# New places for a state-space kernel's side work: u first, z between the convolutions, output projection behind x_proj

## The chip, the cores and the metric

The kernel runs on one core of a Trainium2 chip. The core has five engines with programs of their own: TensorE (PE, matrix products), VectorE (DVE), ScalarE (ACT), GpSimd (POOL) and SyncE (SP, which issues DMAs). Each engine works its program in order; engines wait for one another on semaphores. The metric is the device time of one execution in microseconds, the median of several runs.

## The reference

Two layers are computed: attention with a mixture of experts, then a state-space layer with a second mixture of experts. Only the state-space part of the second layer is touched:

```
def _mamba(x, in_w, conv_w, conv_b, xproj_w, dt_w, dt_b, A_log, D, out_w):
    u, z = jnp.split(jnp.einsum('bld,ed->ble', x, in_w), 2, axis=-1)
    u = silu(causal depthwise convolution of u, 4 taps, + conv_b)
    x_dbl = jnp.einsum('bld,ed->ble', u, xproj_w)
    dt = softplus(x_dbl[..., :16] @ dt_w.T + dt_b)
    Bm, Cm = x_dbl[..., 16:32], x_dbl[..., 32:]
    dA = jnp.exp(dt[..., None] * -jnp.exp(A_log))
    dBu = dt[..., None] * Bm[:, :, None, :] * u[..., None]
    h_t = dA_t * h_(t-1) + dBu_t ;  y_t = sum over states of h_t * C_t
    return jnp.einsum('bld,ed->ble', (y + u * D) * silu(z), out_w)

xn = layernorm(x) * gamma + beta
return x + _mamba(xn, forward weights) + _mamba(xn reversed in time, backward weights) reversed
```

There are 8 batches of 1024 tokens of width 256; u and z have 512 channels, and each channel has 16 states.

## The kernel before

**Tiling.** A batch is worked in four chunks of 512 tokens: s = 0 and 1 run forward, s = 2 and 3 backward. A chunk has 16 groups G of 32 channels with 4 states each on the 128 partitions, times 4 such quads n: 64 steps m = 4G + n. Four groups make one block c of 128 channels (4 blocks). Each engine has a function `main(b, s, m)` for what every step needs, and tables of side work that `beside` emits behind `main` at given steps.

**The main work of a step or a group.** ScalarE makes the exponential of dt*A (L1594) into `ps_e`, a PSUM ring of 4, so it can be four steps ahead of VectorE. VectorE scans h over the 512 tokens (L1721). Ahead of its scans, a group's h is filled with dt*u*B (the B-product): TensorE spreads dt*u of 32 channels over the partitions into the one PSUM tile `ps_r` (L1774, `spread`), and VectorE multiplies by B (L1706) behind the first scan of the group before; of each four groups, the fourth is multiplied on GpSimd (L1548) from rows `dur` that a DMA brings. GpSimd multiplies h by C (L1540, two halves per group). TensorE sums over the states into `ps_y` (L1788, `sum_n`, two groups at a time, with the skip product u*D at L1782 in front of each block). VectorE multiplies the sum by silu(z) (L1746, `gate`, one per block).

**Rings.** h lies in a ring of 6 slots; `SLOTS` says which group of a batch (64 of them) uses which slot, and `freed` which sum must be done before a slot is filled again. Ten groups, 24 to 33, rotate through 5 slots, so that 64 groups come out even. `ps_a`, two PSUM tiles, is shared by all side products in an order that `local_slot` numbers; a product waits until ScalarE (or the add) has taken the one two places before it.

**Side work.** While a chunk is scanned, the next chunk is prepared (tables FRONT, and FRONT0 when it is the first of a batch): u product and copy, convolution (4 taps as matmuls) and copy, Silu, x_proj, dt product, softplus as Abs, Relu, Exp and Ln, then dt = sum and dt*u on GpSimd (L1570, L1572). dt goes to DRAM (`dt_out`) and comes back spread over the partitions (`dt_in`, L1440) because each group of 32 channels is wanted four times; dt*u likewise (`du_in`, L1449). OWN makes z and the gates of the chunk itself, FIN the last gate, the output projection (L1861) and its addition (L1756, L1759) for the chunk before. PREP2 and PREP3 load and normalise the next batch, with statistics on VectorE and GpSimd, NORM normalises the finished one.

Each table gives for each engine the step of its own program. An engine's steps don't come at the same time as another's: ScalarE's are up to four scans ahead of VectorE's, GpSimd's and TensorE's behind. The order on an engine is that of the tables; an operation whose input is late holds all that stand behind it.

## Time and profile before

| | |
|---|---|
| median of 3 runs | 8317.23 us (8283.78 to 8324.22) |
| profiled execution | 8312.88 us, its span 8311.1 us |
| busy in the span | PE 6520.0, DVE 5161.9, ACT 3369.8, POOL 4274.6 us |
| scans (L1721) | first at 2947.4 us, last at 7121.7 us |

Times in rows are microseconds from the span's start. In a row of the timeline the first number is the start, the second the length, then engine, line, operation, output<-input, shapes and how many such operations are merged; the bracket gives the idle time of the engine before it and what ended it.

### The profile page before, as it was taken

What the parts mean: (1) busy time and instruction counts of PE and PEld (TensorE: products, weight loads), DVE (VectorE), ACT (ScalarE), POOL (GpSimd) and SP (SyncE); (2) the same over time, 40 slices, a digit from 0 to 9 for tenths busy, and PEclk for the clock granted to TensorE, in tenths of its full rate; (3) what the DMA queues carried; (4) which work ended last, traced back from release to release, by engine and by line L of the source; (5) the groups of instructions that cost most, each with busy time, mean ns of one, the idle gap of its engine ahead of it and who ended that gap; (6) DMA issues with size and microseconds to landing.
All of it is one profiled execution on the core that took longest, in us unless ns stands there. A gap on an engine that the chain in (4) does not pass through costs nothing. (4 is left out here: it accounts for less than half of the span.)

```text
span 8311.1 us, 93030 instructions
## 1 busy us (share of the span) xinstructions
PE 6520.0 (78%) x25353; PEld 3068.8 (37%) x25353; DVE 5161.9 (62%) x6712; ACT 3369.8 (41%) x5974; POOL 4274.6 (51%) x2638
## 2 busy tenths in 40 slices
PE   7889999877777577777777777777678687669997
PEld 3444444434455322222222222222223222446665
DVE  6666666636411178887888878888888888431113
ACT  2334444442000155555555555556555555211111
POOL 3221222200122277787877778777877788223333
PEclk8999999988778788888888888888888788679999
DMA  4222233313234333333333333332333233222224
GB/s 89 60 54 52 60 63 63 58 52 99 73 91 100 84 86 86 72 88 78 94 78 76 81 84 90 90 75 73 93 75 98 65 89 75 93 57 47 56 58 107
DMA packets 416599, 636.78 MB, mean 77 GB/s; under 512 B 62534, under 2 KB 227718, under 8 KB 413766
## 3 DMA queue, kind: packets, MB, share of 16 engines
q1 hardware_dynamic: 377110, 569.68, 27.7%
q0 software_dynamic: 38960, 60.97, 4.0%
q8 instruction: 219, 3.59, 0.2%
q14 instruction: 310, 2.54, 0.1%
HBM read 489.85 MB, written 147.10 MB: 77 GB/s over the span
## 5 line engine op out<-in xcount | busy, mean ns | idle before, releaser
L1540 POOL TENSOR_TENSOR ss_h<-ss_h,ss_C 128x1024 f32<-128x1024 f32 x1024 | 2404.0, 2369 | 602.4 <-ACT ss_hs L1605 252.1
L1594 ACT ACTIVATE ss_ps_e<-ss_dtr,ss_A 128x512 f32<-128x512 f32 x2048 | 1375.0, 688 | 831.2 <-DVE ss_h L1721 523.9
L1721 DVE TENSOR_TENSOR_SCAN ss_h<-ss_ps_e,ss_hs,ss_h 128x512 f32<-128x512 f32 x1024 | 1250.8, 1269 | 266.7 <-ACT ss_ps_e L1594 264.6
L1721 DVE TENSOR_TENSOR_SCAN ss_h<-ss_ps_e,ss_h 128x512 f32<-128x512 f32 x1024 | 1186.2, 1206 | 283.5 <-ACT ss_ps_e L1594 282.0
L403 ACT ACTIVATE at_pt<-at_psT 128x512 f32<-128x512 f32 (+3 forms) x1536 | 711.8, 490 | 1063.0 <-PE at_psT L575 798.4
L1774 PE MATMUL ss_ps_r<-ss_dtu,ss_rep 128*128 128x512 f32 x768 | 537.2, 788 | 750.1 <-DVE ss_h L1706 540.8
L1788 PE MATMUL ss_ps_y<-ss_h,ss_sel 128*32 128x512 f32 x4096 | 993.1, 627 | 12.7 <-POOL ss_h L1540 12.4
L1706 DVE TENSOR_TENSOR ss_h<-ss_ps_r,ss_B 128x2048 f32<-128x2048 f32 x384 | 871.0, 2268 | 133.2 <-PE ss_ps_r L1774 68.0
L457 DVE TENSOR_REDUCE at_mx<-at_ring 128x1 f32<-128x512 f32 (+3 forms) x1536 | 783.7, 552 | 210.4 <-PE at_ring L548 128.7
L1548 POOL TENSOR_TENSOR ss_h<-ss_dur,ss_B 128x1024 f32<-128x1024 f32 x256 | 598.1, 2359 | 241.7 <-PE ss_ps_y L1788 235.8
L545 PE MATMUL at_ring<-at_Ks,at_Qs 96*128 96x512 bf16 (+3 forms) x1536 | 516.6, 351 | 62.9 <-DVE at_mx L457 52.4
L572 PE MATMUL at_psT<-at_Qs,at_Ks 99*128 99x512 bf16 (+3 forms) x1536 | 526.1, 346 | 46.7 <-ACT at_pt L403 21.0
L1774 PEld LDWEIGHTS ss_ps_r<-ss_dtu,ss_rep 128*128 128x128 f32 x768 | 146.0, 226 | 1080.9 <-DVE ss_h L1706 738.7
L1788 PEld LDWEIGHTS ss_ps_y<-ss_h,ss_sel 128*32 128x32 f32 x4096 | 223.4, 115 | 782.6 <-issue 672.0
L2172 POOL DMA_INDIRECT acc<-ce_yb,ce_idx x128 | 202.4, 1581 | 534.6 <-DVE ce_yb L2251 515.1
L2231 ACT ACTIVATE ce_hT<-ce_ps_h 128x512 f32<-128x512 f32 x256 | 152.9, 597 | 769.7 <-PE ce_ps_h L2207 769.7
L1835 PE MATMUL ss_ps_a<-ss_upad,ss_convd 128*128 128x512 f32 x1024 | 458.2, 595 | 0.0
L2219 PE MATMUL ce_ps_y<-ce_w,ce_hT 128*128 128x256 f32 x2048 | 451.5, 381 | 1.4 <-ACT ce_hT L2231 1.4
L2207 PE MATMUL ce_ps_h<-ce_xT,ce_w 128*128 128x512 f32 x1024 | 446.7, 594 | 0.0
L1825 PE MATMUL ss_ps_a<-ss_xnT,ss_inwz 128*128 128x512 f32 x512 | 298.1, 725 | 148.7 <-ACT ss_sz L1653 148.7
L2219 PEld LDWEIGHTS ce_ps_y<-ce_w,ce_hT 128*128 128x128 f32 x2048 | 387.7, 191 | 56.6 <-ACT ce_hT L2231 3.0
L572 PEld LDWEIGHTS at_psT<-at_Qs,at_Ks 99*128 99x128 bf16 x1536 | 151.3, 99 | 504.9 <-ACT at_pt L403 347.3
(240 smaller groups left out, 9184.3 us busy)
## 6 DMA issues: line engine op xcount, KB each, us to landing
ss_dtr<-ss_scr_dt SPq DMA_DIRECT2D x512, 256.0 KB, 4.8
ss_B<-ss_scr SPq DMA_DIRECT2D x128, 256.0 KB, 5.0
ss_scr_dt<-ss_upad SPq DMA_DIRECT2D x128, 256.0 KB, 2.0
ss_dur<-ss_scr_du SPq DMA_DIRECT2D x512, 64.0 KB
ss_C<-ss_scr SPq DMA_DIRECT2D x256, 128.0 KB, 6.0
at_scr<-at_parts SPq DMA_DIRECT2D x32, 768.0 KB, 3.9
at_Qs<-at_scr SPq DMA_DIRECT2D x192, 128.0 KB, 4.8
at_Ks<-at_scr SPq DMA_DIRECT2D x192, 128.0 KB, 7.0
```

The lines of the kernel that those rows point to most:

```text
L403: nc.scalar.activation(pt[:, o // 4 % PTB, h, 0:hi - lo], psT[:, o % STB, 0:hi - lo], ACT.Exp, scale=HD ** -0.5).then_inc(exp_done, 1)
L457: nc.vector.tensor_reduce(mx[:, h, qt, ck:ck + 1], R[:, 0:w], AX, ALU.max).then_inc(ring_free, 1)
L545: last = nc.tensor.matmul(R[:, 0:hi - lo], Qs[0:KS, c, h, P * qt:P * qt + P], Ks[0:KS, c, h, lo:hi], start=True, stop=not diagonal)
L572: last = nc.tensor.matmul(psT[:, bank, 0:hi - lo], Ks[0:KM, c, 4 * g + h, P * j:P * j + P], Qs[0:KM, c, 4 * g + h, lo:hi], start=True, sto ...
L1540: nc.gpsimd.tensor_tensor(x, x, C4[:, 2 * half:2 * half + 2], ALU.mult).then_inc(S["g_ok"], 1)
L1548: nc.gpsimd.tensor_tensor(h[:, ring(s, G), 2 * half:2 * half + 2], dur[:, :].unsqueeze(1).broadcast_to([P, 2, CW]), B4[:, s % 2, 2 * half: ...
L1594: nc.scalar.activation(ps_e[:, m % E], dtr[:, k % 2, G % GB], ACT.Exp, scale=A[:, d, G, n:n + 1]).then_inc(S["exp_ok"], 1)
L1706: nc.vector.tensor_tensor(h[:, ring(s, G)], ps_r[:, :].unsqueeze(1).broadcast_to([P, QN, CW]), B4[:, s % 2], ALU.mult).then_inc(S["bu_ok"], 1)
L1721: nc.vector.tensor_tensor_scan(x, ps_e[:, m % E], x, hs[:, G, n:n + 1] if s % CH else 0.0, ALU.mult, ALU.add).then_inc(S["h_ok"], 1)
L1774: nc.tensor.matmul(ps_r[:, :], rep[:, g, :], dtu[:, s % 2, c], start=True, stop=True).then_inc(S["rep_full"], 1)
L1788: last = nc.tensor.matmul(ps_y[rows, :], sel[:, :], h[:, ring(s, g), n], start=False, stop=(n == QN - 1))
L2219: last = nc.tensor.matmul(ps_y[:, half, D * j:D * j + D], hT[:, q % 2, c, tok:tok + P], w2[:, e, c, :], start=(c == 0), stop=(c == FC - 1))
```

## The change

The steps in the tables are new, the ring's slots and the order in `ps_a` follow, and the buffer of y changes:

- **Tables.** u is made at TensorE's steps 0 to 6 instead of 12 to 18 and copied at ScalarE's 6 to 12; convolutions at 9 to 20, z at 11 to 22 between them; x_proj at 27; the output projection at 29 and 34 instead of 19 and 21; dt products at 36 to 42, dt*u on GpSimd from 45 instead of 48. `dt_in` stands at SP's step 52, ahead of the second `dt_out`. The last chunk of a batch has tables of its own (OWN3, FIN3, FRONT0): its preparation of the next batch's first chunk comes later than before, with softplus at 61 and 63 and dt*u from 57. The second statistics of the next batch move from s = 3 to the end of s = 2.
- **TensorE's `main`.** A spread is issued at the third step of a group instead of the first, a sum one step later.
- **Slots.** The groups that reuse a slot after five groups lie in s = 3.
- **y.** The gate writes into `dtu` instead of `u`, and the projection reads it there. Waits go along: u's copy waits for dt*u of the chunk before, the convolution's copy for its sums and dt*u, the dt copy for the projection two chunks back, the gate for the store of dt*u. The wait for the adds moves from `conv` to `dt`.

```
-SLOTS = [g % 6 for g in range(24)] + [g % 5 for g in range(10)] + [g % 6 for g in range(30)]
+SLOTS = [g % 6 for g in range(48)] + [int(slot) for slot in "0213405234012345"]
...
-        FIN = {"vector": {8: [("gate", 3)], **each("add", 22, 25)},
-               "tensor": each("out", 19, 21)}
-        OWN = {"tensor": each("z", 4, 6, 9, 11),
-               "scalar": {**each("z", 9, 10, 13, 14), 16: [("zsilu",)]},
-               "vector": {24 + 16 * k: [("gate", k)] for k in range(3)}}
-        NORM = {"vector": {27: [("out_stat",)]}, "gpsimd": {32: [("out_stat",)]},
+        FIN = {"vector": {10: [("gate", 3)], **each("add", 33, 38)},
+               "tensor": each("out", 29, 34)}
+        FIN3 = {"vector": {10: [("gate", 3)], **each("add", 47, 50)},
+                "tensor": each("out", 44, 46)}
+        OWN = {"tensor": each("z", 11, 14, 19, 22),
+               "scalar": {**each("z", 17, 20, 25, 31), 32: [("zsilu",)]},
+               "vector": {31: [("gate", 0)], 42: [("gate", 1)], 58: [("gate", 2)]}}
+        OWN3 = {"tensor": each("z", 9, 10, 11, 13),
+                "scalar": {**each("z", 15, 16, 18, 19), 21: [("zsilu",)]},
+                "vector": {26: [("gate", 0)], 42: [("gate", 1)], 58: [("gate", 2)]}}
+        NORM = {"vector": {39: [("out_stat",)]}, "gpsimd": {36: [("out_stat",)]},
...
-        PREP2 = {"sync": {29: [("y_load",)]}, "vector": {38: [("in_stat", 0)]}, "gpsimd": {39: [("in_stat", 0)]},
+        PREP2 = {"sync": {40: [("y_load",)]}, "vector": {46: [("in_stat", 0)], 61: [("in_stat", 1)]},
+                 "gpsimd": {43: [("in_stat", 0)], 58: [("in_stat", 1)]},
                  "scalar": each("in_norm0", *range(54, 54 + TT))}
-        PREP3 = {"vector": {1: [("in_stat", 1)]}, "gpsimd": {1: [("in_stat", 1)]},
-                 "tensor": each("xnT", 12, 13, 14, 15),
-                 "scalar": {**{m: [("in_norm1", c) for c in cs] for m, cs in {5: (0, 1), 6: (2, 3), 7: (4, 5), 8: (6, 7)}.items()},
-                            **each("xnT", 15, 17, 18, 19)}}
-        CHAIN = {"sync": {39: [("bc",)], **{50 + 4 * c: [("dt_out", c)] for c in range(3)}, 62: [("dt_out", 3)],
-                          55: [("dt_in", 0)], 61: [("du_in", 0)]},
-                 "tensor": {**each("conv", 23, 25, 27, 29), 36: [("xproj",)], **each("dt", 40, 41, 43, 45)},
-                 "scalar": {**each("conv", 26, 28, 30, 32), 33: [("silu",)], 38: [("xproj",)], 39: [("halo",)],
-                            **each("dt", 43, 44, 46, 48), 49: [("softplus", 0)], 51: [("softplus", 1)]},
-                 "gpsimd": {48 + 4 * c: [("dtu", c)] for c in range(IC)}}
-        FRONT = {**CHAIN, "tensor": {**each("u", 12, 14, 16, 18), **CHAIN["tensor"]},
-                 "scalar": {**each("u", 15, 17, 19, 21), **CHAIN["scalar"]}}
-        FRONT0 = {**CHAIN, "tensor": {**each("u", 16, 17, 18, 20), **CHAIN["tensor"]},
-                  "scalar": {**each("u", 20, 21, 22, 23), **CHAIN["scalar"]}}
-        WEIGHTS = {"sync": {32: [("weights",)]}}
+        PREP3 = {"tensor": each("xnT", 14, 15, 17, 18),
+                 "scalar": {**each("in_norm1", *range(4, 4 + TT)), **each("xnT", 19, 20, 22, 23)}}
+        FRONT = {"sync": {35: [("bc",)], **each("dt_out", 50, 54, 58, 62), 52: [("dt_in", 0)], 56: [("du_in", 0)]},
+                 "tensor": {**each("u", 0, 2, 4, 6), **each("conv", 9, 12, 17, 20), 27: [("xproj",)],
+                            **each("dt", 36, 37, 41, 42)},
+                 "scalar": {**each("u", 6, 8, 10, 12), **each("conv", 16, 19, 23, 27), 28: [("silu",)], 34: [("xproj",)],
+                            35: [("halo",)], **each("dt", 42, 43, 47, 48), 49: [("softplus", 0)], 51: [("softplus", 1)]},
+                 "gpsimd": each("dtu", 45, 49, 53, 57)}
+        FRONT0 = {"sync": {48: [("bc",)], **each("dt_out", 57, 60, 62, 63), 58: [("dt_in", 0)], 61: [("du_in", 0)]},
+                  "tensor": {**each("u", 19, 20, 21, 22), **each("conv", 25, 27, 29, 33), 42: [("xproj",)],
+                             **each("dt", 49, 50, 52, 54)},
+                  "scalar": {**each("u", 24, 25, 26, 27), **each("conv", 32, 34, 36, 40), 41: [("silu",)], 48: [("xproj",)],
+                             49: [("halo",)], **each("dt", 55, 56, 58, 60), 61: [("softplus", 0)], 63: [("softplus", 1)]},
+                  "gpsimd": each("dtu", 57, 59, 61, 63)}
+        WEIGHTS = {"sync": {38: [("weights",)]}}
...
                     elif kind == "u":
                         need(act, dt_out[op[1]], 16 * q)
+                        need(act, S["dtu_ok"], IC * (q - 1) + op[1] + 1)
...
                     elif kind == "conv":
                         c = op[1]
-                        need(act, S["o_full"], 2 * (q - 1))
+                        need(act, S["sum_ok"], GN // 2 * (q - 1))
+                        need(act, S["dtu_ok"], IC * (q - 1))
...
                         c = op[1]
-                        need(act, S["bu_ok"], product(b, s - 1, 0))
+                        need(act, S["o_full"], 2 * (q - 1))
...
+                        dve.wait_ge(du_out[k], 16 * q + 16)
                         dve.wait_ge(S["sum_ok"], GN // 2 * q + 2 * k + 2)
-                        y = u[:, p, k] if d == 0 else u[:, p, k, ::-1]
+                        y = dtu[:, p, k] if d == 0 else dtu[:, p, k, ::-1]
...
                 def main(b, s, m):
-                    ahead, behind = shifted(b, s, m, 2 * QN), shifted(b, s, m, -14)
-                    if m % QN == 0 and ahead and (m // QN + 2) % GB != GB - 1:
+                    ahead, behind = shifted(b, s, m, 2 * QN), shifted(b, s, m, -15)
+                    if m % QN == 2 and ahead and (m // QN + 2) % GB != GB - 1:
                         spread(ahead[0], ahead[1], ahead[2] // QN)
-                    if m % (2 * QN) == 6 and behind:
+                    if m % (2 * QN) == 7 and behind:
                         sum_n(behind[0], behind[1], behind[2] // QN)
...
                     elif kind == "conv":
...
-                        if c < 2:
-                            need(pe, S["o_free"], 2 * (q - 2) + c + 1)
...
                     elif kind == "dt":
...
+                        if c < 2:
+                            need(pe, S["o_free"], 2 * (q - 2) + c + 1)
```

`local_slot` and `out_slot` number the tiles of `ps_a` in the new order: u 0 to 3, then a convolution and a z in turn, x_proj, the two output tiles and dt.

## Rows read from the trace of the kernel before

**Rows 1.** Stretches of the fifth batch, its four chunks summed: us, then engines' busy us.

```profile
sum 528.60, PE 396.67 PEld 141.12 DVE 432.64 ACT 294.26 POOL 417.10; mean PE 99.17 PEld 35.28 DVE 108.16 ACT 73.57 POOL 104.27
```

**Rows 2.** What VectorE waited for over the stage, 2947 to 7125: us, times, longest.

```profile
DVE ss_h L1721 <- ACT ss_ps_e L1594: 546.5, 268, 8.5
DVE ss_u L1746 <- PE ss_ps_y L1788: 93.3, 30, 5.5
DVE ss_h L1706 <- PE ss_ps_y L1788: 65.2, 16, 7.0
DVE ss_x L1759 <- PE ss_ps_a L1861: 25.0, 7, 3.6
```

**Rows 3.** The same of ScalarE.

```profile
ACT ss_u L1650 <- PE ss_ps_a L1835: 459.0, 124, 9.3
ACT ss_ps_e L1594 <- DMA ss_dtr<-ss_scr_dt: 298.0, 32, 14.0
```

**Rows 4.** Timeline of ScalarE in s1 of that batch.

```profile
5229.89 0.69 ACT L1650 ACTIVATE ss_u<-ss_ps_a,ss_cb 128x512 f32<-128x512 f32 x1 [8.04 <-PE ss_ps_a L1835]
...
5243.20 1.28 ACT L1661 ACT_TABLE_LOAD   x1
5244.50 1.91 ACT L1661 ACTIVATE ss_u<-ss_u 128x2048 f32<-128x2048 f32 x1
```

**Rows 5.** Timeline of VectorE, s1 and the first scan of s2.

```profile
5178.44 1.28 DVE L1721 TENSOR_TENSOR_SCAN ss_h<-ss_ps_e,ss_hs,ss_h 128x512 f32<-128x512 f32 x1 [3.07 <-ACT ss_ps_e L1594]
...
5248.44 3.63 DVE L1721 TENSOR_TENSOR_SCAN ss_h<-ss_ps_e,ss_hs,ss_h 128x512 f32<-128x512 f32 x3 [3.69 <-ACT ss_ps_e L1594]
...
5277.91 2.29 DVE L1706 TENSOR_TENSOR ss_h<-ss_ps_r,ss_B 128x2048 f32<-128x2048 f32 x1 [6.74 <-PE ss_ps_y L1788]
...
5309.19 1.22 DVE L1721 TENSOR_TENSOR_SCAN ss_h<-ss_ps_e,ss_h 128x512 f32<-128x512 f32 x1 [6.36 <-ACT ss_ps_e L1594]
```

**Rows 6.** Timeline of SP late in s1.

```profile
5293.25 0.35 SPq L1503 DMA_DIRECT2D ss_scr_dt<-ss_upad  x1
...
5300.08 0.34 SPq L1503 DMA_DIRECT2D ss_scr_dt<-ss_upad  x1
...
5301.76 1.74 SPq L1440 DMA_DIRECT2D ss_dtr<-ss_scr_dt  x4
```

**Rows 7.** Timeline of VectorE early in s3.

```profile
5462.83 1.28 DVE L1721 TENSOR_TENSOR_SCAN ss_h<-ss_ps_e,ss_hs,ss_h 128x512 f32<-128x512 f32 x1 [8.20 <-ACT ss_ps_e L1594]
```

**Rows 8.** Timeline of GpSimd late in s1.

```profile
5285.18 4.65 POOL L1548 TENSOR_TENSOR ss_h<-ss_dur,ss_B 128x1024 f32<-128x1024 f32 x2 [12.76 <-PE ss_ps_y L1788]
...
5292.09 1.08 POOL L1570 TENSOR_TENSOR ss_upad<-ss_upad,ss_dtu 128x512 f32<-128x512 f32 x1
```

**Rows 9.** Timeline of TensorE in s1.

```profile
5212.16 3.60 PE L1825 MATMUL ss_ps_a<-ss_xnT,ss_inwu 128*128 128x512 f32 x8
5215.60 7.07 PE L1861 MATMUL ss_ps_a<-ss_outw,ss_u 128*128 128x256 f32 x32
5222.60 3.63 PE L1788 MATMUL ss_ps_y<-ss_h,ss_sel 128*32 128x512 f32 x16
5226.15 3.70 PE L1835 MATMUL ss_ps_a<-ss_upad,ss_convd 128*128 128x512 f32 x8
5229.69 1.02 PE L1774 MATMUL ss_ps_r<-ss_dtu,ss_rep 128*128 128x512 f32 x2
...
5266.51 2.08 PE L1774 MATMUL ss_ps_r<-ss_dtu,ss_rep 128*128 128x512 f32 x2 [4.68 <-DVE ss_h L1706]
```

**Rows 10.** DMA issues of the page: KB each, us to landing.

```profile
ss_scr_dt<-ss_upad SPq DMA_DIRECT2D x128, 256.0 KB, 2.0
```

**Rows 11.** Stretches of s1, TensorE: us, busy us, granted clock, DMA share, GB/s.

```profile
5178.00:5200.00 22.00, 16.59 (x44) 0.87 0.76 183
5200.00:5256.00 56.00, 55.21 (x173) 0.99 0.25 58
...
5289.00:5303.00 14.00, 5.72 (x6) 0.52 0.15 50
```

18 lines of the change are left out of this document (11 added, 7 removed).

## The prediction

> **What bounds the kernel now.** I read the stretches of one batch first [rows 1]. The changed stage runs from 2947 to about 7125 us: 8 batches of 4 chunks (I call them s0 to s3) of 64 steps. The fifth batch takes 528.6 us; VectorE is busy 432.6 of it, GpSimd 417.1, TensorE 396.7, ScalarE 294.3. No engine is full. VectorE is the nearest to it and does the scans, one per step, so a batch can't fall below 433 without other work, and GpSimd stands 16 behind. The room is VectorE's idle time, 96 us a batch.
>
> Second view: what VectorE waits for over the stage [rows 2]. 546.5 us go to the exponentials of ScalarE, 68 a batch; 93.3 to the partial sums that a gate reads, 12 a batch; 65.2 to a free slot of the ring of h, 8 a batch; 25.0 to the output projection, 3 a batch. Yet ScalarE is far from full. So, third, what ScalarE waits for [rows 3]: 459.0 us for the convolution's result, 298.0 for the dt rows. Its program is in order: while it stands at a convolution that TensorE has not finished, the exponentials behind it stand too. The timeline shows it: it stands 8.04 us at the first convolution of a chunk, is then without its lead of four exponentials, and pays a table load of 1.28, a Silu of 1.91 and a second load in the open [rows 4]; VectorE loses 3.69 at the scan behind that [rows 5]. The same place comes once in every chunk.
>
> Two other waits have causes of their own. At a chunk's first step VectorE stood 6.36 us, and 3.07 at that of the chunk before [rows 5]: the load of dt was issued at 5301.76, behind the store of the second piece of dt (5300.08), though the first had been stored from 5293.25 on [rows 6]; SP's program puts the load at step 55, behind the second store at 54. And in s3 ScalarE stops for statistics placed late; VectorE loses 8.20 there [rows 7]. The ring's 6.74 comes in s1 [rows 5], where ten groups rotate through five slots and GpSimd stands 12.76 for a later sum [rows 8].
>
> **The change, part by part, per batch.** Sums are VectorE's time against the profiled execution, 8312.9 us around its 8311.1 span; the median of the runs shown is 4 us higher.
>
> *Leads (ScalarE 6 or 7 steps behind TensorE instead of 3).* The exponentials' 68 us divide into some 15.5 at the first steps (6.36 in s2, near 3.07 in the other three), 8 at the statistics and 44.5 inside the chunks. With six steps, some 10 us, between a result's place on TensorE and on ScalarE, of which four are ScalarE's lead and two TensorE's own time, the 44.5 should go; if TensorE is later than that they stay. What hides ScalarE's Silu then is its lead: from the end of scan 23 it needs exponential 27, a copy, exponential 28, and 4.5 for Silu and loads, 7.1 with the next exponential, while VectorE takes five scans at 1.18 (3.63 for three that overlap) and one product at 2.2 [rows 5], 8.1. The Silu of z, now at step 32, is as tight. I leave 3 us a batch for both: minus 41.
>
> *dt chain, s0 to s2.* The load stands at SP's step 52, ahead of the second store, and GpSimd's dt*u three steps earlier. GpSimd will stand a few us at step 45 for the logarithm, which ScalarE still ends behind its step 51; in s1 it stood 12.76 there before [rows 8]. The load is issued over 5 us earlier. The first-step waits of s1 to s3 go: minus 12.5. Behind the moved load SP has the du load at 56 and three stores; they only follow GpSimd's pace, and the C load behind them at the next chunk's start gains, as the last dt*u is three places further from the end.
>
> *dt chain, s3 into the next batch.* Here it moves the other way: the logarithm from step 51 to 63, dt*u from 48 to 57. From the end of scan 59: an exponential, a load and the logarithm 3.8, add and multiply on GpSimd 1.1 each [rows 8], the spread matmul 1.0 [rows 9]: the B-product of step 60 starts at 7.0 instead of 1.2. Then the store 2.0 [rows 10] and 7.4 from the load's issue (5301.76) to the scan (5309.19) [rows 5, 6]: 14.3, where VectorE would be at 12.7. With ScalarE's dt pieces crowded ahead, some 9 us, against 3 now: plus 6.
>
> *Statistics into s2* (steps 46 and 61), the same instructions: minus 8. Their cover is that GpSimd reaches its step 58 about 7 us into s3, while VectorE has exponentials up to step 4, 10 us; without it some of the 8 stays. y_load goes from SP's step 29 to 40 and now stands behind the second add at step 38; some 12 us are left to step 46, which I take as enough.
>
> *Slots.* The five-slot stretch leaves s1 and s2 and goes to s3, as eight reuses at a distance of five groups: minus 8. In s3 the sum that frees such a slot stands only one step ahead of the product that wants it. At group 5 VectorE arrives 27 us into the chunk; GpSimd ends the chunk before some 12 us into s3, then makes a B pair, 4.65 [rows 8], and four C-products of the same size each half of that, 26, and the sum and its skip product take 4.5 more: 4 late. At group 9 TensorE, with all of xnT, z, u and two convolutions ahead, ends the sum 5 late, and at group 13, behind both output products, 3.5: plus 12.
>
> *Gates and adds* come 2 to 25 steps later: minus 15, with 6 left at the gate of step 26 in s3, whose sum stands behind the four u products: minus 9. y goes into dtu instead of u, so u is freed by the sums and not by the projection; the added waits (u on dt*u of the chunk before, conv on its sums, the gate on the du store) are over long before. The o_free wait moves from conv to dt on TensorE: dt 1 at step 37 stands until the add at VectorE's step 38, behind it the sum that gate 1 reads at 42. That fits within tenths; I take 0, and 4 if TensorE runs at its lower clock.
>
> *TensorE's order: where the change costs.* A pair of u products is 3.60, a pair-sum 3.63, a convolution 3.70, a spread 1.02 [rows 9]; back to back they overlap by 0.1 to 0.2. The two output products, 7.07, leave the front for steps 29 and 34, where the wait for xproj's bank and the adds have room; four z, 7, are spread between the convolutions. u now leads the chunk, and u 2 and u 3 need a PSUM bank that ScalarE frees at its steps 6 and 8, which is 9.4 us after the chunk starts. Behind u 3 stand, up to the spread of group 6 at step 18, two sums, three convolutions, two z and three spreads, 27 us and 1 for a bank: 37. VectorE wants that spread after scan 20: 21 scans at 1.18, four products at 2.2, a gate 0.6: 34.2. It is 2.5 late, in s0 to s2. GpSimd's last C-product comes up to 14 us into the chunk and holds the sum of step 7: 1.5 more at group 4. For spread 2, which the old order had ahead of a chunk's first products and which now follows u 0 and the sum of step 63, I have bounds alone: nothing, or the 6 that it costs if both run at twice their time, as a spread of 2.08 and not 1.02 shows [rows 9]. I take 1.5, nearer the first, since a stall there also lets GpSimd catch up. 5.5 a chunk in three chunks: plus 16.5.
>
> On TensorE's clock: 0.99 was granted where it had work without a break, 0.52 late in a chunk, where it mostly stood [rows 11]. The Trainium skill ("TensorE: Matmul & The Clock Gate", section "Loop structure matters more than you think") says that the clock stays up where the loop keeps matmuls dense and falls over long waits. By that rule this change, which thins the second half of a chunk, starts each chunk at the lower level; the 1.5 would be 6 and the sum behind it longer too; that is the half-eaten case below. The trace agrees as far as the order before goes.
>
> Sum per batch: minus 41, 12.5, 8, 8 and 9, plus 6, 12 and 16.5: minus 44. Eight batches: 352 us, 8312.9 to about **7960**.
>
> **The rivals.** *Deeper gain (0.17).* s3's ring and spreads don't fall behind: of the 34.5 new us 10 stay. Minus 68 a batch, 7770. For it: TensorE stands idle for a quarter of the batch [rows 1]. Against: s3 keeps norm, xnT, z, u and convolutions in 40 steps.
>
> *Half of it eaten (0.22).* The chunks start at the lower clock: spread 2 costs 6 and the sum of step 7 another 3.6 in each of s0 to s2, and gate 1 4: some 9 more a chunk after what overlaps. Minus 17 a batch, 8175. For it: the 0.52 of the old order ahead of a chunk's start [rows 11].
>
> *Slower (0.07).* The clock stays low up to the sum of step 15. TensorE's front work to there, 27 us, takes 54, and VectorE waits 27 in each of s0 to s2: plus 81, and 18 for the dt chain and the slots, against 78.5 saved, or 8 x 20.5 on top of 8312.9: 8480. It decides from about 20 us lost per front. Against: the 22 us after a chunk's start were granted 0.87 and the next 56 us 0.99 [rows 11].
>
> *The waits only change names (0.06).* ScalarE's places don't match its true lead, and each wait comes back one operation later: 8310.
>
> **How the numbers follow.** Forecast 0.48, with 7880 to 8050 as its own range. For eight in ten I take in the deeper case nearly whole and the half-eaten one: 7780 to 8180. What a measurement of this kernel can tell from no change is about 0.5%. Faster 0.87, same 0.06, slower 0.07.
>
> **What would show it.** Right: the convolution's 459 us of ScalarE gone below 100; VectorE's ring waits only in s3; first-step waits only at s0, with a new wait of some 6 at step 60 of s3; a new wait for the spread's PSUM tile of 30 us or more in all; chunk lengths near 117, 112, 123 and 132. Wrong: if VectorE's largest wait is still for the exponentials inside the chunks, the leads don't hold; if the granted clock at a chunk's start is 0.5 for ten us or more, the half-eaten case holds.

## The result, and the profile after

The changed kernel takes 7982.4 us (median of 4 runs, 7978.0 to 7987.6) against 8320.7 for the kernel before (4 runs beside them): a ratio of 0.9593, 95% interval 0.9571 to 0.9614. That is 338 us faster; the forecast was 352 us and 7960.

Lines have moved: the exponential is L1604 now (before L1594), the scan L1733 (L1721), the B-product L1718 (L1706), the gate L1759 (L1746), the spread L1787 (L1774), the skip product L1795 (L1782), the sum L1801 (L1788), the convolution L1846 on TensorE (L1835) and its copy L1662 on ScalarE (L1650), the products of u and z L1838 (L1825).

First the stretches of the fifth batch of the changed kernel, a row for each chunk s0 to s3: length, then the engines' busy us, the granted clock of TensorE, the DMA share and GB/s.

```profile
4880.31:4991.35 111.04, 93.57 (x264) 32.72 (x258) 105.09 (x98) 77.59 (x137) 94.85 (x49) 0.90 0.40 99
4991.35:5105.01 113.66, 96.48 (x273) 33.86 (x272) 105.59 (x83) 69.96 (x97) 102.88 (x50) 0.89 0.39 93
5105.01:5225.61 120.60, 99.77 (x287) 34.59 (x288) 110.81 (x116) 76.44 (x135) 107.34 (x54) 0.88 0.41 108
5225.61:5368.24 142.63, 103.89 (x288) 37.20 (x284) 106.34 (x83) 74.67 (x108) 109.94 (x55) 0.81 0.25 64
sum 487.93, PE 393.71 PEld 138.36 DVE 427.83 ACT 298.65 POOL 415.01; mean PE 98.43 PEld 34.59 DVE 106.96 ACT 74.66 POOL 103.75
```

The same view of the kernel before, whose sum is [rows 1]:

```profile
5054.25:5178.41 124.16, 95.90 (x270) 34.07 (x268) 105.71 (x98) 75.06 (x135) 103.60 (x53) 0.86 0.36 88
5178.41:5309.16 130.75, 100.43 (x280) 35.10 (x276) 106.34 (x82) 69.12 (x99) 101.75 (x49) 0.86 0.33 79
5309.16:5439.53 130.37, 96.65 (x270) 34.56 (x272) 110.17 (x99) 74.96 (x136) 106.86 (x53) 0.83 0.39 100
5439.53:5582.89 143.36, 103.73 (x290) 37.39 (x288) 110.44 (x98) 75.16 (x112) 104.93 (x53) 0.81 0.28 66
```

The busy times hardly differ; what went is idle time. s0, s1 and s2 are 13, 17 and 10 us shorter, and VectorE is idle for only 6, 8 and 10 us in them. s3 is as long as before: what it lost in old stalls it got back in new ones. Over the stage, first scan to last, the profiled executions differ by 310.9 us (4174.3 before, 3863.4 after). The first scan also comes 13.7 us earlier, but that is no work of the change: in the profiles of its variants below it comes anywhere from 2935.3 to 2963.3.

What VectorE waits for in the stage, to be read against [rows 2] (us, times, longest):

```profile
DVE ss_h L1718 <- PE ss_ps_r L1787: 157.4, 70, 7.6
DVE ss_h L1718 <- PE ss_ps_y L1801: 115.6, 25, 6.5
DVE ss_dtu L1759 <- PE ss_ps_y L1801: 92.9, 31, 4.6
DVE ss_h L1733 <- ACT ss_ps_e L1604: 56.6, 38, 4.1
DVE ss_dtu L1759 <- ACT ss_sz L1669: 36.4, 24, 1.7
```

And ScalarE, against [rows 3]:

```profile
ACT ss_ps_e L1604 <- DVE ss_h L1733: 1227.5, 1045, 9.3
ACT L1604 <- DMA ss_dtr<-ss_scr_dt: 64.9, 6, 11.2
ACT ss_u L1662 <- PE ss_ps_a L1846: 60.3, 24, 2.8
```

The convolution's 459.0 are 60.3, the dt rows' 298.0 are 74.1 (64.9 on the table load's row, 9.2 on the exponential's own), and ScalarE's largest wait is now for VectorE: it leads. VectorE's wait for exponentials fell from 546.5 to 56.6. Three of the other waits grew: the ring from 65.2 to 115.6, the spread's tile to 157.4, and the gate's wait for silu(z) to 36.4.

Where they lie, VectorE's timeline, first the four stalls of s1 and then the larger ones of s3 (start, length, the operation behind the stall; the bracket has the idle time ahead of it and what ended it):

```profile
5012.71 2.29 DVE L1718 TENSOR_TENSOR ss_h<-ss_ps_r,ss_B 128x2048 f32<-128x2048 f32 x1 [1.00 <-PE ss_ps_r L1787]
...
5029.34 2.29 DVE L1718 TENSOR_TENSOR ss_h<-ss_ps_r,ss_B 128x2048 f32<-128x2048 f32 x1 [2.73 <-PE ss_ps_r L1787]
...
5048.10 0.69 DVE L1759 TENSOR_TENSOR ss_dtu<-ss_ps_y,ss_sz 128x512 f32<-128x512 f32 x1 [1.32 <-ACT ss_sz L1669]
...
5070.34 0.69 DVE L1759 TENSOR_TENSOR ss_dtu<-ss_ps_y,ss_sz 128x512 f32<-128x512 f32 x1 [3.02 <-PE ss_ps_y L1801]
...
5257.01 2.29 DVE L1718 TENSOR_TENSOR ss_h<-ss_ps_r,ss_B 128x2048 f32<-128x2048 f32 x1 [4.14 <-PE ss_ps_y L1801]
...
5273.68 1.28 DVE L1733 TENSOR_TENSOR_SCAN ss_h<-ss_ps_e,ss_hs,ss_h 128x512 f32<-128x512 f32 x1 [2.76 <-ACT ss_ps_e L1604]
...
5281.71 0.69 DVE L1759 TENSOR_TENSOR ss_dtu<-ss_ps_y,ss_sz 128x512 f32<-128x512 f32 x1 [4.43 <-PE ss_ps_y L1801]
...
5298.35 2.29 DVE L1718 TENSOR_TENSOR ss_h<-ss_ps_r,ss_B 128x2048 f32<-128x2048 f32 x1 [5.06 <-PE ss_ps_y L1801]
...
5331.34 2.29 DVE L1718 TENSOR_TENSOR ss_h<-ss_ps_r,ss_B 128x2048 f32<-128x2048 f32 x1 [4.91 <-PE ss_ps_y L1801]
...
5360.37 2.29 DVE L1718 TENSOR_TENSOR ss_h<-ss_ps_r,ss_B 128x2048 f32<-128x2048 f32 x1 [7.61 <-PE ss_ps_r L1787]
...
5368.26 1.22 DVE L1733 TENSOR_TENSOR_SCAN ss_h<-ss_ps_e,ss_h 128x512 f32<-128x512 f32 x1 [2.05 <-ACT ss_ps_e L1604]
```

In s1 these are all the stalls there are, 8 us, at steps 12, 20, 31 and 42. In s3 the ring stops VectorE at steps 16, 32 and 48, the exponential at 25 and the gate at 26, and the spread that opens the next batch at step 60; its 34 us are as much as before (33).

Last, TensorE around the start of s1 (us, busy us, granted clock, DMA share, GB/s), in two answers of the same view:

```profile
4983.00:4990.00 7.00, 1.86 (x2) 0.53 0.29 84
```

```profile
4991.30:5001.30 10.00, 10.00 (x29) 0.88 0.23 79
5001.30:5013.30 12.00, 11.93 (x36) 1.00 1.05 238
```

At 4983 TensorE stood most of the time and was granted 0.53, near the lower of its two levels, 1.2 GHz. From the chunk's start on it worked without a break, and the clock rose: the first ten us had 0.88, the next twelve 1.00.

### The profile page after: what moved, and what is told of

The parts are those of the page before. It is cut to its first block and busy times, and to the rows that moved or that the text cites. A ratio compares the mean times of both kernels' runs of the same rounds, so it can differ in the third digit from the quotient of the medians.

```text
span 7985.8 us, 93210 instructions
## 1 busy us (share of the span) xinstructions
PE 6486.5 (81%) x25353; PEld 3052.7 (38%) x25353; DVE 5124.5 (64%) x6712; ACT 3404.3 (43%) x5974; POOL 4257.4 (53%) x2638
## 5 line engine op out<-in xcount | busy, mean ns | idle before, releaser
L1604 ACT ACTIVATE ss_ps_e<-ss_dtr,ss_A 128x512 f32<-128x512 f32 x2048 | 1393.3, 687 | 1254.4 <-DVE ss_h L1733 1227.5
L1733 DVE TENSOR_TENSOR_SCAN ss_h<-ss_ps_e,ss_hs,ss_h 128x512 f32<-128x512 f32 x1024 | 1235.8, 1265 | 35.4 <-ACT ss_ps_e L1604 35.4
L1733 DVE TENSOR_TENSOR_SCAN ss_h<-ss_ps_e,ss_h 128x512 f32<-128x512 f32 x1024 | 1174.2, 1204 | 21.2 <-ACT ss_ps_e L1604 21.2
L1801 PE MATMUL ss_ps_y<-ss_h,ss_sel 128*32 128x512 f32 x4096 | 1056.2, 660 | 93.8 <-POOL ss_h L1550 93.4
L1718 DVE TENSOR_TENSOR ss_h<-ss_ps_r,ss_B 128x2048 f32<-128x2048 f32 x384 | 873.1, 2274 | 334.5 <-PE ss_ps_r L1787 218.9
L1787 PE MATMUL ss_ps_r<-ss_dtu,ss_rep 128*128 128x512 f32 x768 | 499.3, 737 | 470.8 <-DVE ss_h L1718 401.7
L1801 PEld LDWEIGHTS ss_ps_y<-ss_h,ss_sel 128*32 128x32 f32 x4096 | 229.6, 119 | 941.1 <-issue 681.8
L1846 PE MATMUL ss_ps_a<-ss_upad,ss_convd 128*128 128x512 f32 x1024 | 466.2, 599 | 3.4 <-ACT ss_upad L1657 2.4
L1787 PEld LDWEIGHTS ss_ps_r<-ss_dtu,ss_rep 128*128 128x128 f32 x768 | 144.9, 216 | 743.3 <-DVE ss_h L1718 509.0
```

The source lines that it names most:

```text
L1604: nc.scalar.activation(ps_e[:, m % E], dtr[:, k % 2, G % GB], ACT.Exp, scale=A[:, d, G, n:n + 1]).then_inc(S["exp_ok"], 1)
L1718: nc.vector.tensor_tensor(h[:, ring(s, G)], ps_r[:, :].unsqueeze(1).broadcast_to([P, QN, CW]), B4[:, s % 2], ALU.mult).then_inc(S["bu_ok"], 1)
L1733: nc.vector.tensor_tensor_scan(x, ps_e[:, m % E], x, hs[:, G, n:n + 1] if s % CH else 0.0, ALU.mult, ALU.add).then_inc(S["h_ok"], 1)
L1787: nc.tensor.matmul(ps_r[:, :], rep[:, g, :], dtu[:, s % 2, c], start=True, stop=True).then_inc(S["rep_full"], 1)
L1801: last = nc.tensor.matmul(ps_y[rows, :], sel[:, :], h[:, ring(s, g), n], start=False, stop=(n == QN - 1))
```

## The experiments

Every time is compared with the changed kernel's 7982.4 unless another is named; every ratio, with its 95% interval, is to the kernel before (0.9593 for the changed kernel). The start of the stage alone differs by up to 30 us between these executions, so for small differences I also give the stretch from first to last scan in the profiled execution, 3863.4 for the changed kernel. How well it repeats shows in chunks that an edit doesn't touch: s0 and s1 take 111.1 and 113.7 us, as means over six batches, both in the changed kernel and in the run with the late statistics.

**Leads undone.** ScalarE's side copies in s0 to s2 three steps behind TensorE's again.

```
-"scalar": {**each("z", 17, 20, 25, 31), 32: [("zsilu",)]},
+"scalar": {**each("z", 14, 17, 22, 25), 26: [("zsilu",)]},
...
-"scalar": {**each("u", 6, 8, 10, 12), **each("conv", 16, 19, 23, 27), 28: [("silu",)], 34: [("xproj",)],
+"scalar": {**each("u", 3, 5, 7, 9), **each("conv", 12, 15, 20, 23), 24: [("silu",)], 30: [("xproj",)],
-           35: [("halo",)], **each("dt", 42, 43, 47, 48), 49: [("softplus", 0)], 51: [("softplus", 1)]},
+           31: [("halo",)], **each("dt", 39, 40, 44, 45), 49: [("softplus", 0)], 51: [("softplus", 1)]},
```

> The changed kernel (7982 us) with ScalarE's copies of u, convolution, z, xproj and dt put back to 3 steps behind TensorE's products in s0 to s2; all else as changed. If the longer leads carry the gain (minus 41 us a batch in the forecast, three of four chunks of it), ScalarE's waits for the convolution's result come back to 250 us or more and the time rises by about 30 us a batch, to 8180 to 8260. Rival: the gain came from taking the output projection and z out of TensorE's front, so results are ready 3 steps later as well; then ScalarE's waits grow by under 100 us and the time stays within 50 us, below 8030.

8143.6 us, ratio 0.9788 (0.9754 to 0.9822): 161 slower, 138 by the stretch; the stage of this execution also starts 23 us later. The waits of VectorE and of ScalarE in that run:

```profile
DVE ss_h L1733 <- ACT ss_ps_e L1604: 300.1, 161, 4.4
DVE ss_h L1718 <- PE ss_ps_r L1787: 119.4, 51, 7.6
...
DVE ss_dtu L1759 <- PE ss_ps_y L1801: 50.4, 25, 4.6
...
ACT ss_u L1662 <- PE ss_ps_a L1846: 310.5, 95, 5.7
```

The exponentials' wait grows by 243 us as the convolution's comes back, but the spread's wait falls by 38, the gate's two, 129 together, by some 79: a late VectorE finds those done. In s0 to s2 the largest new stalls are two scans, at steps 25 and 27, some 4 us each, behind the Silu of u and that of z. In s1 of the fifth batch ScalarE first stands at a convolution, then does both Silus with their table loads in the open (ScalarE's row, then VectorE's):

```profile
5124.63 0.69 ACT L1662 ACTIVATE ss_u<-ss_ps_a,ss_cb 128x512 f32<-128x512 f32 x1 [5.65 <-PE ss_ps_a L1846]
...
5137.17 2.46 DVE L1733 TENSOR_TENSOR_SCAN ss_h<-ss_ps_e,ss_hs,ss_h 128x512 f32<-128x512 f32 x2 [3.94 <-ACT ss_ps_e L1604]
5143.50 1.28 DVE L1733 TENSOR_TENSOR_SCAN ss_h<-ss_ps_e,ss_hs,ss_h 128x512 f32<-128x512 f32 x1 [3.87 <-ACT ss_ps_e L1604]
```

The leads are a cause, though less of the gain than the theory said. One thing went along: the two Silus now stand two steps apart (24 and 26) instead of four, and how much of the second stall is due to that was not tried; the leads alone in the old order, below, leave the Silu of z where it was.

**Old slots.** The five-slot stretch in s1 and s2 again.

```
-SLOTS = [g % 6 for g in range(48)] + [int(slot) for slot in "0213405234012345"]
+SLOTS = [g % 6 for g in range(24)] + [g % 5 for g in range(10)] + [g % 6 for g in range(30)]
```

> The changed kernel with the ring's slots as before (ten groups through five slots, in s1 and s2). If the slots are worth what the forecast says, VectorE's waits for the ring go from s3 (14 us a batch in the changed trace) to s1 step 48 and s2 steps 0 and 16, and GpSimd stands some 10 us at its step 48 of s1 again; the sum is near even in VectorE's own waits, and GpSimd's stand adds 5 to 15 us a batch: 8000 to 8090. Rival: the slots are neutral, the waits only change chunk: 7970 to 7995.

7973.1 us, 0.9584 (0.9554 to 0.9615): no difference by the times, and by the stretch 3832.9, 30 less. s3 falls from 142.6 to 132.1 us and s1 and s2 grow from 113.7 and 120.6 to 116.2 and 125.1; the last chunk of all falls from 119.0 to 102.1. The new slots gain nothing, and by the stretch they cost: 7 us a batch left s1 and s2, 10.5 came to s3.

**Late dt load.** The load of dt behind the second store, dt*u at its old places.

```
-52: [("dt_in", 0)], 56: [("du_in", 0)]},
+55: [("dt_in", 0)], 61: [("du_in", 0)]},
...
-"gpsimd": each("dtu", 45, 49, 53, 57)}
+"gpsimd": each("dtu", 48, 52, 56, 60)}
```

> The changed kernel with the load of dt back at SP's step 55, behind the second store, the du load at 61 and dt*u on GpSimd back at 48, 52, 56, 60 in s0 to s2. The forecast priced this part at 12.5 us a batch: first-step waits of 3 to 7 us come back at s1, s2 and s3 and the time is 8050 to 8090. Rival: with ScalarE's chain on time the logarithm ends early enough that the order on SP costs nothing: below 8000, no first-step waits.

8043.2 us, 0.9671 (0.9639 to 0.9703): 61 slower (57 by the stretch), just under the range given. VectorE's stalls at the first steps of s1, s2 and s3 come back (3.1, 2.5 and 2.6 us, means of four batches), and ScalarE's wait for the dt rows with them:

```profile
ACT ss_ps_e L1604 <- DMA ss_dtr<-ss_scr_dt: 227.9, 25, 12.1
```

It was 9.2. The mechanism holds; its size is 7.6 us a batch.

**Late statistics.** The second statistics at step 1 of s3 again.

```
-        PREP2 = {"sync": {40: [("y_load",)]}, "vector": {46: [("in_stat", 0)], 61: [("in_stat", 1)]},
-                 "gpsimd": {43: [("in_stat", 0)], 58: [("in_stat", 1)]},
+        PREP2 = {"sync": {40: [("y_load",)]}, "vector": {46: [("in_stat", 0)]},
+                 "gpsimd": {43: [("in_stat", 0)]},
...
-        PREP3 = {"tensor": each("xnT", 14, 15, 17, 18),
+        PREP3 = {"vector": {1: [("in_stat", 1)]}, "gpsimd": {1: [("in_stat", 1)]},
+                 "tensor": each("xnT", 14, 15, 17, 18),
```

> The changed kernel with the second statistics of the next batch back at step 1 of s3. The forecast priced this at 8 us a batch: ScalarE waits some 15 us for the normalisation's factors early in s3, VectorE 8 behind it; 8030 to 8060. Rival: TensorE's late work and the ring hold s3 anyway, so an earlier wait is absorbed: below 8005.

8098.9 us, 0.9748 (0.9710 to 0.9787): 116 slower (98 by the stretch), well above what was expected. s3 takes 159.6 us instead of 142.6, s2 117.1 instead of 120.6. ScalarE's wait for the statistics goes from 47.5 to 153.0 us, and in s3 VectorE loses not only 8.0 for an exponential but 3.2 at the ring in step 0 and 1.5 more at the ring in step 16. The 3.2 are what s2 saved: without VectorE's own statistics it reaches s3 3.5 us earlier and waits there. In all, where the changed kernel has 115.6 and 56.6:

```profile
DVE ss_h L1719 <- PE ss_ps_y L1802: 150.6, 32, 6.5
DVE ss_h L1734 <- ACT ss_ps_e L1605: 116.2, 45, 8.1
```

**Spread at the group's first step**, the sum one step earlier.

```
-ahead, behind = shifted(b, s, m, 2 * QN), shifted(b, s, m, -15)
-if m % QN == 2 and ahead and (m // QN + 2) % GB != GB - 1:
+ahead, behind = shifted(b, s, m, 2 * QN), shifted(b, s, m, -14)
+if m % QN == 0 and ahead and (m // QN + 2) % GB != GB - 1:
...
-if m % (2 * QN) == 7 and behind:
+if m % (2 * QN) == 6 and behind:
```

> The changed kernel with TensorE's main program as before: the spread at the first step of a group, the sum one step earlier, all tables of the change kept. It undoes the one part that the change moved later on TensorE. Theory (mid-group spread is worth something because TensorE no longer stands in its program at a product of VectorE that is still two scans away): TensorE's wait for VectorE at the spread grows from 399 us by over 60, the side products behind it come later, 7.98 ms becomes 8020 to 8060. Rival (the late spread is pure cost, as the forecast had it: 157 us of VectorE's waits for the spread's tile): these fall below 60 us and the time is 7870 to 7930.

8000.1 us, 0.9615 (0.9565 to 0.9664), stretch 3858.3: no difference that can be told, so neither case. TensorE's wait for VectorE's product did grow, from 399 to 458 us, as the theory asked; and VectorE's for the spread's tile grew too, to 194.6, while the gates' two waits fell from 129 to 69. The stalls only change places: steps 12 and 20 to 20 and 28. The place of spread and sum, taken alone, is worth nothing in this kernel.

**Convolutions behind the spread of the same step.**

```
-                 "tensor": {**each("u", 0, 2, 4, 6), **each("conv", 9, 12, 17, 20), 27: [("xproj",)],
+                 "tensor": {**each("u", 0, 2, 4, 6), **each("conv", 10, 12, 18, 20), 27: [("xproj",)],
...
-                  "tensor": {**each("u", 19, 20, 21, 22), **each("conv", 25, 27, 29, 33), 42: [("xproj",)],
+                  "tensor": {**each("u", 19, 20, 21, 22), **each("conv", 26, 27, 30, 34), 42: [("xproj",)],
```

> The changed kernel with TensorE's four convolutions one step later where they stood ahead of a spread of the same step or the next (steps 10, 12, 18, 20 instead of 9, 12, 17, 20; 26, 27, 30, 34 instead of 25, 27, 29, 33 in the last chunk), so that the spread goes first. Theory (VectorE's stalls of 0.9 at step 12 and 2.7 to 3.4 at step 20 of s0 to s2 are the queue of u products and convolutions ahead of the spread, a size of the forecast's TensorE term): these fall to under 1 us a chunk, the wait for the spread's tile from 157 to below 80, and the time to 7880 to 7920. Rival (a product that VectorE starts earlier only waits for GpSimd's side, or ScalarE then stands at the later convolution): ScalarE's wait at the convolution, 60 us now, more than doubles and the time is within 7960 to 8010.

7955.3 us, 0.9572 (0.9518 to 0.9626), stretch 3825.5: 27 us by the medians, which the intervals don't tell from nothing, and 38 by the stretch; the theory asked for 62 to 102. The stalls at steps 12 and 20 go but for 0.5 or less, but s0 to s2 get one of 3.2 to 3.7 at step 28, behind the same work; the wait for the spread is 150.1, not 80, and the convolution's wait on ScalarE rises from 60 to 155 as the rival said.

**Slots moved** to groups where VectorE comes later: 13, 29, 45 and 49 of a batch.

```
-SLOTS = [g % 6 for g in range(48)] + [int(slot) for slot in "0213405234012345"]
+SLOTS = [int(slot) for slot in "0123450123450213450213450213402513042513042534012345012345012345"]
```

> The changed kernel with another list of the ring's slots: the groups that reuse a slot early lie at groups 13, 29, 45 and 49 of a batch (step 48 of s0, s1, s2 and step 0 of s3) instead of four in s3. Theory (the ring waits in s3, 4 to 5 us each at steps 16, 32 and 48, are paid in full): VectorE's ring waits fall from 116 us to below 40 and the time to 7870 to 7920. Rival (s3 is held by TensorE, which also does xnT, u and z there, and by the dt chain at its end, so that a ring wait removed comes back as a wait for the spread, the gate or the exponential, as the run with the old slots, 7973, suggests): ring waits fall as much, other waits in s3 grow by most of it, and the time is 7950 to 7990.

7960.6 us, 0.9582 (0.9542 to 0.9621), stretch 3821.2. The ring's wait falls from 115.6 only to 55.8, and 42 us of the stage go; by the times no difference can be told. The time lies in the rival's range, but not for the rival's reason: s3 keeps its gain (34 us idle become 24, its length 142.6 becomes 132.1). s0 and s1 grow by 2.5 each, for ring stalls of 3 at their own step 48.

**Leads alone, in the old order.** The kernel before with ScalarE's copies three steps later.

```
-"scalar": {**each("conv", 26, 28, 30, 32), 33: [("silu",)], 38: [("xproj",)], 39: [("halo",)],
-           **each("dt", 43, 44, 46, 48), 49: [("softplus", 0)], 51: [("softplus", 1)]},
+"scalar": {**each("conv", 29, 31, 33, 35), 36: [("silu",)], 42: [("xproj",)], 43: [("halo",)],
+           **each("dt", 46, 47, 49, 51), 52: [("softplus", 0)], 54: [("softplus", 1)]},
...
-"scalar": {**each("u", 15, 17, 19, 21), **CHAIN["scalar"]}}
+"scalar": {**each("u", 18, 20, 22, 24), **CHAIN["scalar"]}}
...
-"scalar": {**each("u", 20, 21, 22, 23), **CHAIN["scalar"]}}
+"scalar": {**each("u", 22, 23, 24, 26), **CHAIN["scalar"]}}
```

> The kernel before with one part of the change alone: ScalarE's places for the side copies three steps later (u 18 to 24, convolutions 29 to 35, Silu 36, x_proj 42, dt 46 to 51, softplus 52 and 54), so that it trails TensorE by six steps instead of three; TensorE's order is that of before. Theory (u first and the dt load ahead are what make room for longer leads: without them the chain to dt ends three steps later): ScalarE's wait for the convolution falls from 459 us to below 150 and VectorE's waits for exponentials inside the chunks fall by half or more, but its wait at the first step of a chunk grows by some 4 us, and of the gain of 330 a part comes: 8150 to 8250. Rival (the lead alone is the change): 8040 to 8120 and the first-step waits stay near those of before. Second rival (no room, all is given back at the end of the chain): 8290 or more.

8169.1 us, 0.9828 (0.9769 to 0.9886) of the kernel before (8313.1 beside it): 144 us of the gain, 151 by the stretch, in the theory's range. VectorE's exponential waits fall from 546.5 to 266.3, of which the first steps, 5.4 to 6.7 us in all four chunks, now are most:

```profile
DVE ss_h L1721 <- ACT ss_ps_e L1594: 266.3, 63, 8.5
...
ACT ss_u L1650 <- PE ss_ps_a L1835: 193.9, 117, 2.4
```

The convolution's wait is 193.9 and not below 150; the chain to dt ends later, as was expected of the old order.

**Leads, dt load and statistics in the old order.** The same, with two more parts of the change.

```
-"vector": {38: [("in_stat", 0)]}, "gpsimd": {39: [("in_stat", 0)]},
+"vector": {38: [("in_stat", 0)], 61: [("in_stat", 1)]},
+"gpsimd": {39: [("in_stat", 0)], 58: [("in_stat", 1)]},
...
-PREP3 = {"vector": {1: [("in_stat", 1)]}, "gpsimd": {1: [("in_stat", 1)]},
-         "tensor": each("xnT", 12, 13, 14, 15),
+PREP3 = {"tensor": each("xnT", 12, 13, 14, 15),
...
-55: [("dt_in", 0)], 61: [("du_in", 0)]},
+52: [("dt_in", 0)], 61: [("du_in", 0)]},
```

> The kernel before with the three parts that were worth most when undone alone (161, 61 and 116 us), and with nothing else of the change: ScalarE's places three steps later (as in the run of the leads alone), the load of dt at SP's step 52 ahead of the second store, and the second statistics at the end of s2. TensorE's order, spread, slots and gates are those of before. Rival (u first, z between the taps, the late projection and the mid-group spread are worth nothing by themselves): 8169 less 61 and 116, 7970 to 8010, about the time of the whole change. Theory (the order makes room for the chain to dt: with u at TensorE's steps 12 to 18 the logarithm can come only at ScalarE's step 54 and not 51): VectorE's waits at the first steps of s1 to s3 stay at 3 us or more each, those for the gates' sums and for the output projection at 15 us a batch or more, and the time is 8040 to 8100.

8055.8 us, 0.9679 (0.9636 to 0.9723): inside the theory's range, but not for its first reason. The first-step waits did go, even with the logarithm at step 54: some 2 us are left at s0 and under 0.7 elsewhere. It is 73 us above the changed kernel (53 by the stretch), and the waits name the second reason, the sums that the gates want and the projection ahead of its adds:

```profile
DVE ss_u L1746 <- PE ss_ps_y L1788: 175.4, 56, 6.7
DVE ss_h L1706 <- PE ss_ps_r L1774: 117.3, 64, 5.7
DVE ss_h L1706 <- PE ss_ps_y L1788: 109.7, 24, 6.8
DVE ss_x L1759 <- PE ss_ps_a L1861: 39.9, 14, 3.6
DVE ss_h L1721 <- ACT ss_ps_e L1594: 33.6, 30, 4.4
```

Against the changed kernel the gates' sums cost 83 us more and the projection 58 (39.9, and 17.9 at the other add), while the waits for the spread, silu(z) and the exponentials are 100 shorter in all. The ring's wait is no part of it: 109.7 here, 115.6 there.

**The small stalls taken away together**, from the changed kernel: the moved slots and the convolutions of the runs above, and

```
-        OWN = {"tensor": each("z", 11, 14, 19, 22),
-               "scalar": {**each("z", 17, 20, 25, 31), 32: [("zsilu",)]},
-               "vector": {31: [("gate", 0)], 42: [("gate", 1)], 58: [("gate", 2)]}}
+        OWN = {"tensor": each("z", 11, 14, 19, 26),
+               "scalar": {**each("z", 17, 20, 25, 32), 33: [("zsilu",)]},
+               "vector": {35: [("gate", 0)], 44: [("gate", 1)], 58: [("gate", 2)]}}
...
-                 "vector": {26: [("gate", 0)], 42: [("gate", 1)], 58: [("gate", 2)]}}
+                 "vector": {30: [("gate", 0)], 42: [("gate", 1)], 59: [("gate", 2)]}}
...
-        PREP3 = {"tensor": each("xnT", 14, 15, 17, 18),
+        PREP3 = {"tensor": {14: [("xnT", 0), ("xnT", 1)], 17: [("xnT", 2)], 18: [("xnT", 3)]},
```

> The changed kernel with the small stalls that its trace shows taken away together: the slots of the run with moved slots; convolutions behind the spread of the same step, and the last z behind that of step 26, so that no spread has more than one side product ahead of it; gates 0 at step 35 (30 in the last chunk), 1 at 44, 2 of the last chunk at 59; the first two transposes together ahead of the sum of step 15. If the stalls simply add, 38 us (convolutions), 42 us (slots), and of the gates' and spread's 3 to 6 a chunk some 80 more are saved: 7790 to 7850. Rival (what is left is set by GpSimd and by TensorE, which then come last in the same places): 7900 to 7950.

8046.2 us, 0.9670 (0.9628 to 0.9713): 64 slower than the changed kernel, outside both cases. s3 did fall, to 127.4 us in the fifth batch, but s0 to s2 take 120.4, 120.3 and 125.4. The waits of VectorE and TensorE name a new place, and behind them the timeline of s1 shows it (gate, skip product, B-product):

```profile
DVE ss_h L1718 <- PE ss_ps_r L1787: 391.8, 125, 8.3
...
PE ss_ps_y L1795 <- DVE ss_dtu L1759: 176.8, 26, 8.0
```

```profile
5101.69 0.66 DVE L1759 TENSOR_TENSOR ss_dtu<-ss_ps_y,ss_sz 128x512 f32<-128x512 f32 x1
...
5102.40 2.08 PE L1795 MATMUL ss_ps_y<-ss_u,ss_skipd 128*128 128x512 f32 x2 [7.10 <-DVE ss_dtu L1759]
...
5109.82 2.29 DVE L1718 TENSOR_TENSOR ss_h<-ss_ps_r,ss_B 128x2048 f32<-128x2048 f32 x1 [6.28 <-PE ss_ps_r L1787]
```

`ps_y` is one tile. The sum at TensorE's step 31 opens the next block and may not write it until gate 0 has read it. With the gate at step 35 TensorE stands 7.10 us there, takes 2.08 for the two skip products, where 1.02 stands in s1 of the changed kernel, and VectorE waits 6.28 for the spread behind. With the gate at 31, in the changed kernel, this wait of TensorE is 12.1 us in the whole stage.

**The same with the last chunk's chain three steps earlier.**

```
-        FIN3 = {"vector": {10: [("gate", 3)], **each("add", 47, 50)},
-                "tensor": each("out", 44, 46)}
+        FIN3 = {"vector": {10: [("gate", 3)], **each("add", 45, 48)},
+                "tensor": each("out", 41, 43)}
...
-                  "tensor": {**each("u", 19, 20, 21, 22), **each("conv", 26, 27, 30, 34), 42: [("xproj",)],
-                             **each("dt", 49, 50, 52, 54)},
-                  "scalar": {**each("u", 24, 25, 26, 27), **each("conv", 32, 34, 36, 40), 41: [("silu",)], 48: [("xproj",)],
-                             49: [("halo",)], **each("dt", 55, 56, 58, 60), 61: [("softplus", 0)], 63: [("softplus", 1)]},
-                  "gpsimd": each("dtu", 57, 59, 61, 63)}
+                  "tensor": {**each("u", 19, 20, 21, 22), **each("conv", 26, 27, 30, 32), 39: [("xproj",)],
+                             **each("dt", 46, 47, 49, 51)},
+                  "scalar": {**each("u", 24, 25, 26, 27), **each("conv", 32, 34, 36, 38), 39: [("silu",)], 45: [("xproj",)],
+                             46: [("halo",)], **each("dt", 52, 53, 55, 57), 58: [("softplus", 0)], 60: [("softplus", 1)]},
+                  "gpsimd": each("dtu", 54, 56, 58, 60)}
```

SP's part goes along: `bc` at 46, the stores of dt at 55, 58, 60 and 62, its load at 56, that of dt*u at 59.

> As the run before, and in the last chunk of a batch the chain from the fourth convolution to dt three steps earlier on every engine (fourth convolution at TensorE's 32, Silu at ScalarE's 39, x_proj at 39, output products at 41 and 43, dt from 46, the logarithm at 60 instead of 63, GpSimd's dt*u from 54). Theory (VectorE's 7.6 us at step 60 of s3 are the logarithm's place, as the forecast had it): this wait falls to 3 to 4, and the time by 25 to 40 below the run before. Rival (TensorE, with all its work in this stretch, only reaches these products as late as now): ScalarE then stands at them, VectorE's wait for exponentials in s3 grows, and the time is within 10 of the run before or above it.

8015.5 us, 0.9628 (0.9588 to 0.9667): 31 below the run before it, though the two intervals overlap; by the stretch 21 (3904.7 to 3883.6). VectorE's wait at step 60 of s3 falls from 8.0 to 4.7, while one of 5.4 (2.0 before) stands at step 36. So the chain that ends in the logarithm holds the product of step 60: moved three steps earlier, it takes 3.3 of the 8.0 with it. By the times, with their overlap, this is not clear; by the stall it is.

**Gate 0 back at step 31**, the last z at 22, all else as in the run before.

```
-        OWN = {"tensor": each("z", 11, 14, 19, 26),
-               "scalar": {**each("z", 17, 20, 25, 32), 33: [("zsilu",)]},
-               "vector": {35: [("gate", 0)], 44: [("gate", 1)], 58: [("gate", 2)]}}
+        OWN = {"tensor": each("z", 11, 14, 19, 22),
+               "scalar": {**each("z", 17, 20, 25, 31), 32: [("zsilu",)]},
+               "vector": {31: [("gate", 0)], 44: [("gate", 1)], 58: [("gate", 2)]}}
```

> As the run with the earlier chain, but gate 0 back at step 31 of s0 to s2 and the last z back at 22. Theory (the tuned run lost because gate 0 at step 35 holds TensorE's sum of step 31, which writes the one tile that the gate reads, and the spreads behind it: 7 us at step 36): TensorE's wait for the gate, 169 us, falls below 20, s0 to s2 take 112 to 117 us a chunk instead of 120 to 125, s3 stays near 124, and the time is 7790 to 7850. Rival (the chunk is held by GpSimd, not by that wait): s0 to s2 stay above 118 and the time above 7930.

7846.4 us (6 runs, 7808.1 to 7858.1), 0.9418 (0.9391 to 0.9444): 136 us below the changed kernel and 468 below the kernel before (8314.8 beside it). The time is at the upper end of the theory's range, and s2 a little above the 117 given. The stretches of its fifth batch:

```profile
4814.20:4927.39 113.19, 92.89 (x272) 33.35 (x267) 105.21 (x99) 77.27 (x137) 99.70 (x51) 0.89 0.39 98
4927.39:5041.21 113.82, 94.06 (x275) 33.41 (x276) 105.69 (x84) 70.45 (x97) 101.91 (x49) 0.91 0.38 91
5041.21:5159.97 118.76, 98.89 (x287) 34.51 (x288) 110.80 (x117) 76.47 (x135) 105.25 (x53) 0.89 0.41 110
5159.97:5281.60 121.63, 97.03 (x279) 35.16 (x276) 106.00 (x84) 74.17 (x108) 107.74 (x54) 0.87 0.30 75
```

TensorE's wait for the gate is 14.4 us. s3 is 21 us shorter than in the changed kernel, and the gain of the stage, 151 us, is there. s0 to s2 are together as long as in the changed kernel, as their stalls only change places: step 20 to step 28 (2.8 to 3.7), gate 1 at 42 to the spread at 44 (3.1 and 3.4), and what goes is taken back by the moved slots at step 48 (3.4 in s0, 2.0 in s1). Gate and last z were put back together, so which of the two cost more wasn't tried apart; the wait names the gate.

## Why the prediction held, and where its steps missed

**The cause was right.** ScalarE's short leads were the largest single part: 161 us when undone alone, 144 when done alone in the old order. Statistics and dt load follow with 116 and 61. The three make 338 us when undone one at a time, which is the whole gain only by chance (by the stretch 293 of 311); done together in the old order they bring some 260. The rest needs the other places, of which the trace of that run names those of gates and output projection. The spread alone is worth nothing, and the slots cost some 30 by the stretch. Three signs that the forecast named are there: the convolution's wait at 60.3, below 100; ring waits in s3 alone; first-step waits at s0 alone.

**The sum, against VectorE's waits.** Per batch (an eighth of the stage), the waits for exponentials fell by 61; leads, dt chain and statistics were to bring 41, 12.5 and 8, 61.5 in all. The ring's grew by 6, where minus 8 and plus 12 were said. The spread's grew by 19; 16.5 were said for TensorE's front, and the dt chain's plus 6 is here too. Gates and adds were to bring 9 and brought nothing. VectorE's busy time also fell, 5161.9 to 5124.5 us over the execution, which no term held.

**Where it was luck.** The stage gained 311 us in the profiled executions, not 352; the first scan, 13.7 us earlier without the change's doing, brings the time closer to 7960. And misses cancel: of the chunk lengths forecast, 117, 112, 123 and 132, there are 111, 114, 121 and 143. s0 is 6 shorter than said, and the forecast splits its sum by term and not by chunk, so no one term can be named for that; s3 is 11 longer.

**Terms that held.** Leads, as idle time: 44.5 us a batch were to go but for 3; some 5 are left, nearly all in s3. dt chain into the next batch: 9 us were said for the spread at step 60 and the first step after it; 7.61 and 2.05 are there. TensorE's front: 2.5 at step 20 and 1.5 at step 12 were said; 2.7 to 3.4 and 0 to 1.0 are there. Slots in s3: 4, 5 and 3.5 were said at groups 5, 9 and 13, and 4.14, 5.06 and 4.91 are there; the run with the old slots gives 10.5 for s3 where the forecast had 12, and 7 gained in s1 and s2 where it had 8. The wait of GpSimd for the logarithm is there too (118.2 us in 31 times).

**Steps that missed.**
- *Leads, as a price.* Undone in s0 to s2 they cost 17 us a batch by the stretch and 20 by the medians; three chunks' share of 41 is 31. The term took VectorE's idle time for the price, but waits behind shrink when these come back.
- *Statistics, minus 8.* They were worth 13.6 a batch (s3 17.1 longer, s2 3.5 shorter). The term took the one stall from [rows 7]; the run with late statistics shows the ring's waits beside it.
- *dt chain of s0 to s2, minus 12.5.* It measured 7.6. Undone, the first-step waits are 2.5 to 3.1 and not the 6.36 that s2 had [rows 5]; that the longer leads catch the difference is argued, not shown.
- *Gates and adds, minus 9.* The waits for the gates' sums, silu(z) and the projection are 129.3 us after and 118.3 before [rows 2]. The 6 left at step 26 of s3 are 4.4, but 1.3 to 1.7 stand at step 31 for the Silu of z in each of s0 to s2, and 3.0 and 3.3 at step 42 of s1 and s2, where the forecast had nothing, or 4 at the lower clock. The sum of step 39 is late, as the forecast saw, but "within tenths" was wrong. That the new places still matter shows in the run of the three parts in the old order, which has 233 there.
- *Spread 2 at step 4, plus 1.5 within bounds of 0 and 6.* It costs nothing: no stall stands there in any chunk. s1 does start at the lower level (0.50 was granted in the 1.3 us ahead of it), and its first sum takes 4.50 us against 3.63 for a later one, but the spread already takes 1.02.
- *s3.* No wait of ScalarE or TensorE was priced for the transposes. The second one stands behind the sum of step 15; ScalarE waits 3.39 for it, its Silu of z follows in the open, and TensorE stands 7.55 for the bank before the first u. VectorE pays 2.76 and 1.04 at steps 25 and 26; 1.29 at step 42 and 3.0 at the spread of step 28 and the gate of 58 were not priced either, and their causes were not followed. These are 8 of the 11 us by which s3 missed; ring and step 60 add some 2, the gate of step 26 gives as much back, and the rest stays open. That the transposes are the root at steps 25 and 26 is read from the rows below and not shown: the tuned run, with the first two moved ahead of that sum, brings TensorE's wait for the bank from 53 to 30 us in all, and step 25 keeps 2.4 to 2.8.
- *The last batch.* Eight batches were taken as alike. In the last, s3 prepares nothing and had little idle time, but the slots stand there too: 119.0 instead of 102.0, and 102.1 with the old slots.

The rows behind the transposes, ScalarE's and TensorE's in s3:

```profile
5257.59 0.78 ACT L1631 ACTIVATE ss_xnT<-ss_ps_a,ss_bet,ss_gam 128x512 f32<-128x512 f32 x1 [3.39 <-PE ss_ps_a L1826]
...
5268.48 9.63 PE L1838 MATMUL ss_ps_a<-ss_xnT,ss_inwu 128*128 128x512 f32 x16 [7.55 <-ACT ss_xnT L1631]
```

**The rivals.** That half would be eaten rested on chunks starting at the lower clock. The clock before s1 is indeed low (0.53), but its first ten us had 0.88 and the next twelve 1.00: with u first, TensorE works without a break from the chunk's start, and the clock is up again before a product of VectorE wants a late spread. The Trainium skill ("TensorE: Matmul & The Clock Gate", section "Loop structure matters more than you think") says that the clock stays up where the loop keeps matmuls back to back and drops over long waits. The trace agrees on both sides, 0.53 where TensorE was busy for 1.86 of 7 us and 1.00 in the dense front. At most the low start shows as the 1.0 at step 12 of s1 and s2, which s0, with 1.00 granted in its first ten us, doesn't have; that this is its cause was not tried. The deeper gain, 68 us a batch, was not this change's, but s3 was its place: the last run, with s3 relieved, has 61 us a batch (528.6 to 467.4). That the waits only change names is true of the spread, and of the slots but for what they cost.

## What to carry to other kernels

An in-order program has a place for each operation, and the right one follows from the engine's lead or lag, not from the step number: here a copy whose input comes from an engine about two steps behind did best six or seven steps later in a program that runs four ahead. Before moving an operation later, look for what its buffer holds back: gate 0 had room on its own engine, but four steps further it stopped TensorE through a tile with a single buffer. And the waits of one engine don't add: 243 us of waits for exponentials that came back cost 138 by the stretch (161 by the medians), because the waits behind them shrank by 120.

## What I had not expected

That stalls can be moved by 20 to 60 us of waits without moving the time: the spread's place changed three waits by 37, 59 and 60 us and the stage by 5. And that the same edits, with one gate four steps later and one z four steps later, turned a gain of 136 us into a loss of 33: s0 to s2 were 6.5 to 7 us longer each. TensorE's clock is part of such stalls: after the 7.10 us at the gate its two skip products were granted a clock of 0.50 and took 2.08 instead of 1.02.
